# Attention products in blocks of 64 rows, each in its own half of TensorE's array

### What is the reference?

```python
Wh = h @ W
Whc = Wh.reshape(B, C, k, Fd)                     # k = 64
e = leaky(jnp.squeeze(Whc @ a, -1), ALPHA)
blocks = adj.reshape(B, C, k, C, k)[:, idx, :, idx, :]
blocks = jnp.transpose(blocks, (1, 0, 2, 3))
scores = jax.nn.softmax(blocks * e[..., :, None], axis=-1)
out = jnp.einsum('bcij,bcjf->bcif', scores, Whc)
y = leaky(out @ W1 + b1, MLP_ALPHA)
y = leaky(y @ W2 + b2, MLP_ALPHA)
y = y @ W3 + b3
z = y + out
# layernorm of z with ln_g, ln_b; then layernorm(x + z)
```

### What does the change do?

The turned probabilities are copied from `pt_ps` to `pT` by one instruction over all 128 partitions, and `pT` has no zeros. Each tile's attention product becomes two: rows 0 to 63 of x with the 64 x 64 block on partitions 0 to 63, and rows 64 to 127 with the block on partitions 64 to 127. The two write 64 columns each to two different banks of PSUM (`two_ps` spans two banks; `pt_ps` and the first half of `sx_ps` lie in one, the second half in the other). The copy to `sx` puts the columns back in the order of the rows. The setup's transpose of W goes to `pt_ps`, and two memsets are gone.

```diff
--- before.py
+++ after.py
@@ -81,7 +81,7 @@
         prob = [sb(f"prob{i}", [P, TG, BLK]) for i in range(2)]
         psum_ = [sb(f"probsum{i}", [P, TG]) for i in range(2)]
         pinv = [sb(f"probinv{i}", [P, TG]) for i in range(2)]
-        pT = [sb(f"pT{i}", [P, TG, 2, BLK]) for i in range(2)]
+        pT = [sb(f"pT{i}", [P, TG * BLK]) for i in range(2)]
         sx = [sb(f"sx{i}", [P, ROWS]) for i in range(2)]
         y1 = [sb(f"y1_{i}", [P, ROWS]) for i in range(2)]
         y2 = [sb(f"y2_{i}", [P, ROWS]) for i in range(2)]
@@ -96,8 +96,11 @@
         stats = [sb(f"stats{i}", [P, TG, 6]) for i in range(2)]
         o = [sb(f"o{i}", [P, TG, F]) for i in range(RING)]
 
-        pt_ps = ps("pt_ps", [P, 512])
-        sx_ps, y1_ps, y2_ps = ps("sx_ps", [P, 512]), ps("y1_ps", [P, 512]), ps("y2_ps", [P, 512])
+
+
+        two_ps = ps("two_ps", [P, 1024])
+        pt_ps, sx_ps = two_ps[:, 0:256], two_ps[:, 256:768]
+        y1_ps, y2_ps = ps("y1_ps", [P, 512]), ps("y2_ps", [P, 512])
         z_ps = [ps(f"z_ps{i}", [P, TG, F]) for i in range(3)]
 
         own_ps = ps("own_ps", [P, 512])
@@ -208,7 +211,6 @@
             pool.memset(eps[:, :], EPS).then_inc(const_made, 1)
             for i in range(2):
                 pool.memset(moments[i][:, :, :, :], 0.0).then_inc(const_made, 1)
-                pool.memset(pT[i][:, :, :, :], 0.0).then_inc(const_made, 1)
 
             def probabilities(g):
                 if real(g):
@@ -276,11 +278,11 @@
                 then(V.tensor_scalar(wmean[:, j:j + 1], wmean[:, j:j + 1], 1.0 / F, None, op0=ALU.mult))
                 V.tensor_scalar(dst[:, :], src[:, :], wmean[:, j:j + 1], None, op0=ALU.subtract).then_inc(made, 1)
 
-            dve.wait_ge(const_made, 10)
+            dve.wait_ge(const_made, 8)
             dve.wait_ge(wa_loaded, 32)
             V.tensor_scalar(a_wide[:, :], ones_f[:, :], a_sb[:, 0:1], None, op0=ALU.mult).then_inc(a_wide_made, 1)
             dve.wait_ge(W_turned, 1)
-            V.tensor_copy(WT[:, :], sx_ps[:, 0:P]).then_inc(WT_made, 1)
+            V.tensor_copy(WT[:, :], pt_ps[:, 0:P]).then_inc(WT_made, 1)
             dve.wait_ge(wa_done, 1)
 
             def e_sums(g, s):
@@ -454,7 +456,7 @@
             act.dma_start(b3_bc[:, :], everywhere(b3)).then_inc(b3_loaded, 16)
             for dst, src in ((W3_sb, W3), (W2_sb, W2), (b1_sb, column(b1)), (b2_sb, column(b2))):
                 act.dma_start(dst[:, :], src[:, :]).then_inc(w_loaded, 16)
-            act.wait_ge(const_made, 10)
+            act.wait_ge(const_made, 8)
 
             def third_weights():
                 S.activation(W3_copy[:, :], W3_sb[:, :], ACT.Identity, accum_out=W3_sum[:, 0:1]).then_inc(W3_summed, 1)
@@ -485,17 +487,14 @@
             def prob_copy(g):
                 if real(g):
                     wait(act, transposed, g)
-                    for k in range(2):
-                        half = slice(BLK * k, BLK * k + BLK)
-                        last = S.activation(
-                            pT[g % 2][half, :, k, :].rearrange("p (t h) i -> p t h i", h=2),
-                            pt_ps[half, 0:2 * P].rearrange("p (h t i) -> p t h i", h=2, t=2), ACT.Copy)
-                    last.then_inc(pT_made, 1)
+                    S.activation(pT[g % 2][:, :].rearrange("p (t h i) -> p t h i", t=2, h=2),
+                                 pt_ps.rearrange("p (h t i) -> p t h i", h=2, t=2), ACT.Copy).then_inc(pT_made, 1)
 
             def sx_copy(g):
                 if real(g):
                     wait(act, sx_done, g)
-                    S.activation(sx[g % 2][:, :], sx_ps[:, :], ACT.Copy).then_inc(sx_made, 1)
+                    S.activation(sx[g % 2][:, :].rearrange("p (s k i) -> p k s i", k=2, i=BLK),
+                                 sx_ps.rearrange("p (k s i) -> p k s i", k=2, i=BLK), ACT.Copy).then_inc(sx_made, 1)
 
             def hidden_1(g):
                 if real(g):
@@ -575,7 +574,7 @@
             T = nc.tensor
             pe.wait_ge(const_made, 4)
             pe.wait_ge(wa_loaded, 32)
-            T.transpose(sx_ps[:, 0:P], W_sb[:, :], ident[:, :]).then_inc(W_turned, 1)
+            T.transpose(pt_ps[:, 0:P], W_sb[:, :], ident[:, :]).then_inc(W_turned, 1)
             pe.wait_ge(a_wide_made, 1)
             pe.wait_ge(WT_made, 1)
             T.matmul(wa_ps, a_wide[:, :], WT[:, :], start=True, stop=True).then_inc(wa_done, 1)
@@ -599,9 +598,12 @@
                 if real(g):
                     wait_dma(pe, x_loaded, g)
                     wait(pe, pT_made, g)
+
                     for s in range(TG):
-                        last = T.matmul(sx_ps[:, s * P:(s + 1) * P], xt[g % RING][:, s, :],
-                                        pT[g % 2][:, s, :, :].rearrange("p t i -> p (t i)"), start=True, stop=True)
+                        for k in range(2):
+                            half = slice(BLK * k, BLK * k + BLK)
+                            last = T.matmul(sx_ps[:, 256 * k + BLK * s:256 * k + BLK * s + BLK], xt[g % RING][half, s, :],
+                                            pT[g % 2][half, BLK * s:BLK * s + BLK], start=True, stop=True)
                     last.then_inc(sx_done, 1)
 
             def layer_1(g):
```

### What does the profiler show before the change?

One profiled execution on the slowest core, in us unless ns is written; L12 is line 12 of the kernel. 1 busy time (PEld: TensorE's weight loads), 2 busy tenths in 40 slices (PEclk: granted clock), 3 DMA queues, 4 the chain that ended last, 5 costly groups with the idle time before them and its releaser, 6 DMA issues.

```text
span 185.9 us, 4532 instructions
## 1 busy us (share of the span) xinstructions
PE 167.2 (90%) x1009; PEld 125.7 (68%) x1009; DVE 159.4 (86%) x976; ACT 159.2 (86%) x588; POOL 140.7 (76%) x238
## 2 busy tenths in 40 slices
PE   2959899999999999999999999999999999999400
PEld 1335667887777777778777778777777777787200
DVE  1484579999999999999999999999999999877780
ACT  2255699999999999999999999999999999988621
POOL 4233566589888888888888888898888888974633
PEclk9987999999999999999999999999999999999955
DMA  3899867778878657666666666777735111222113
GB/s 101 198 218 210 216 184 203 199 187 228 228 217 228 185 161 204 195 180 179 175 188 185 173 192 190 196 197 202 199 114 150 39 45 55 89 80 63 56 56 113
DMA packets 70075, 30.12 MB, mean 162 GB/s; under 512 B 20000, under 2 KB 70048, under 8 KB 70048
## 3 DMA queue, kind: packets, MB, share of 16 engines
q1 hardware_dynamic: 68480, 29.31, 58.3%
q10 hardware_dynamic: 1568, 0.53, 1.3%
HBM read 21.43 MB, written 8.39 MB: 160 GB/s over the span
## 4 chain that ended last, share of the span: by engine, by line
PE 71%; POOL 11%; issue 6%; ACT 4%; DVE 3%; DMA 2%; SPq 1%; POOLq 0%; DVEq 0%; ACTq 0%
PE y_ps L615 14%; PE sx_ps L603 13%; PE y_ps L610 13%; PE z_ps L631 12%; PE z_ps L625 12%; POOL o L243 5%; POOL u L235 3%; PE pt_ps L593 3%; PE z_ps L620 3%; DMA adj<-in_adj 2%; ACT sq_junk L517 1%; POOL prob L216 1%; ACT y L503 1%; ACT pT L490 1%; POOL score L229 1%
## 5 line engine op out<-in xcount | busy, mean ns | idle before, releaser
L243 POOL TENSOR_SCALAR o<-r,rstd,nmr 128x128 f32<-128x128 f32 x96 | 41.8, 449 | 8.6 <-DVE nmr L348 8.6
L603 PEld LDWEIGHTS sx_ps<-pT,x 128*128 128x128 f32 x256 | 33.7, 193 | 15.9 <-issue 13.4
L235 POOL TENSOR_TENSOR u<-x,b_bc 128x512 f32<-128x512 f32 x32 | 40.8, 1273 | 0.0
L356 DVE SCALAR_TENSOR_TENSOR z_ps<-z_ps,rstd,g_bc 128x128 f32<-128x128 f32 x128 | 36.2, 351 | 0.2
L517 ACT ACTIVATE sq_junk<-z_ps 128x128 f32<-128x128 f32 x128 | 33.7, 277 | 2.9 <-PE z_ps L631 1.7
L615 PE MATMUL y_ps<-y,W_sb 128*128 128x512 f32 x64 | 35.9, 643 | 0.2
L631 PEld LDWEIGHTS z_ps<-W3c,y 128*128 128x128 f32 x256 | 32.5, 191 | 4.7 <-ACT y L509 1.6
L289 DVE CUSTOM_DVE_ANT_0 e_junk<-xe,own_ps 128x128 f32<-128x128 f32 x128 | 34.5, 277 | 1.0 <-PE own_ps L581 0.9
L631 PE MATMUL z_ps<-W3c,y 128*128 128x128 f32 x256 | 33.9, 275 | 1.5 <-ACT y L509 1.5
L603 PE MATMUL sx_ps<-pT,x 128*128 128x128 f32 x256 | 34.2, 277 | 0.5 <-ACT pT L490 0.5
L223 POOL TENSOR_TENSOR score<-adj,e_lk 128x256 f32<-128x256 f32 x32 | 19.6, 612 | 19.0 <-ACT e_lk L483 14.4
(11 more groups left out here) (64 smaller groups left out, 228.5 us busy)
## 6 DMA issues: line engine op xcount, KB each, us to landing
x<-in_x SPq DMA_DIRECT2D x32, 256.0 KB, 3.1
out<-o SPq DMA_DIRECT2D x32, 256.0 KB, 3.2
xe<-in_x SPq DMA_DIRECT2D x63, 128.0 KB, 3.4
adj<-in_adj SPq DMA_DIRECT2D x64, 64.0 KB, 2.8
W_sb<-in_L_gnn_W ACTq DMA_DIRECT2D x3, 64.0 KB, 3.5
xe<-in_x ACTq DMA_DIRECT2D x1, 128.0 KB, 2.8
W_sb<-in_L_gnn_W SPq DMA_DIRECT2D x1, 64.0 KB, 2.0
b_bc<-in_L_gnn_b ACTq DMA_DIRECT2D x1, 64.0 KB, 4.3
```

The costliest lines, as they stand in the source:

```text
L235: pool.tensor_tensor(u[g % 4][:, :, :], xt[g % RING][:, :, :], each_tile(b_bc), ALU.add).then_inc(u_made, 1)
L243: last = pool.tensor_scalar(o[g % RING][:, s, :], r[g % RING][:, s, :], rstd[(g + 1) % RING][:, 1, s:s + 1], nmr[g % RING][:, s:s + 1], op ...
L356: last = V.scalar_tensor_tensor(z_ps[g % 3][:, s, :], z_ps[g % 3][:, s, :], rstd[g % RING][:, 0, s:s + 1], g_bc[:, :], op0=ALU.mult, op1=A ...
L603: last = T.matmul(sx_ps[:, s * P:(s + 1) * P], xt[g % RING][:, s, :], pT[g % 2][:, s, :, :].rearrange("p t i -> p (t i)"), start=True, sto ...
```

### How long did it take before?

| | before |
|---|---|
| median of three runs | 187.28 us |
| the profiled execution, its own time | 187.73 us |
| its span | 185.9 us |
| mean granted TensorE clock, share of full | 0.966 |
| busy: TensorE, its weight loads | 167.2 us (90%), 125.7 us (68%) |
| busy: VectorE, ScalarE, GpSimd | 159.4 us (86%), 159.2 us (86%), 140.7 us (76%) |
| attention products (L603), passes | 256, 277 ns each with their pipeline delay |
| weight loads for them | 256, 193 ns each |
| copies to `pT` (L490) | 64, 378 ns each |
| copy `sx_ps` to `sx` (L498), 100 to 150 us | 11, 585 ns each |

### What was expected?

TensorE was taken to bound the steady part. Partial overlap of the half products would add 0.41 us a group to the attention, 13 us in all, on about 187 us: 200 us, range 186 to 214.

### Did it help?

Change in run time: +4.7%.

| | before | after |
|---|---|---|
| median | 187.23 us (4 runs, 187.14 to 187.84) | 195.75 us (4 runs, 195.33 to 197.2) |
| ratio to before, 95% interval | 1 | 1.0466 [1.0429, 1.0504] |
| the profiled execution, its time and span | 187.73, 185.9 us | 195.33, 193.5 us |
| mean granted TensorE clock | 0.966 | 0.962 |
| passes of the attention products | 256 | 512 |

The kernel is slower by 4.7%, 8.5 us. First the page of the kernel after, its spans and busy times and two of its groups of instructions.

A forecast was written before the change was run, and what follows sets the result against it.

The forecast's parts named there:

- TensorE sets the pace: Steady part: waits are TensorE alone, so any change to the attention's 0.89 us comes 32 times, less what other engines withhold.
- The 12 us that ScalarE no longer works: On ScalarE one copy of pT replaces two of 378 ns: 0.38 us a group or 12 us, buying nothing in steady part.
- The gain at the start: Group 0's copies of pT lie on the way to the first product, so perhaps 0.4 us is gained.
- A load costs as much as streaming 128 columns: Attention passes: loads start 0.11 us apart, so the shorter 64-column stream doesn't pay for twice the loads.
- halves loading in turn: Attention products: array halves load one after the other, 16 x 0.11 = 1.76 us a group, 28 us more in all: 215.
- The halves would overlap only in part: Attention products: each half gets its two passes in succession, so about 1.3 us a group, 0.41 more, 13 us in all.
- Passing between whole and half array: TensorE switching between whole and half array: pays "a little", no figure, named only where halves load at the same time.
- the case of full overlap: Attention products: halves load at the same time, 8 x 0.11 = 0.88 us a group, as now; kernel stays near 187.
- The way to a faster kernel: Halves fully side by side, shorter 64-row load: attention about 0.45 us, VectorE limits gain to 6 us, 182 us; faster 0.17.

### Why was the prediction right, and where it was not?

**The main cause.** Dividing the attention products made TensorE go from whole-array to half-array products and back once in each of 32 groups, and this passage costs 0.25 us: 0.09 on the way in, 0.05 in the first step, 0.11 on the way out, the period of a group growing from 4.94 to 5.19 us. With the products made over the whole array again and everything else of the change kept, the kernel took 187.2 us; with the bias product moved between the half products, one more passage each way in 30 groups and no more work, it took 206.0 us, 0.34 us for each. In the steady part TensorE was the only engine without a pause, before and after, so all of it shows: 0.25 us in 32 groups is 8.0 us, and the kernel went from 187.23 us to 195.75. The Trainium skill says in TensorEngine Tiling (Array Packing), Key Properties: "Changing tiling mode (not just tile) drains the TensorE". This trace agrees as far as it goes, with the gaps of 0.09 us in and 0.10 us out and with no load made ahead across either.

**TensorE sets the pace, so that what happens to the attention products counts in full: right.** In the steady part the chain of waits is TensorE alone in both traces. The 12 us that ScalarE no longer works bought nothing in the steady part: the kernel with whole-array products and the single copy stands at 0.998 [0.9961, 1.0] of before. The gain at the start, put at 0.4 us, measured 0.38 us from the turning of the probabilities to the first attention. That attention began 0.6 us earlier in all, but the other 0.2 us came from an input transfer that landed at 7.05 us, before at 7.26. That landing varies: in four more kernels with the single copy it was at 7.35 to 7.78 us, and their first attention began at 12.15 to 12.77 us, where the kernel before had 12.34.

**A load costs as much as streaming 128 columns, so the shorter stream gains nothing: right.** Products of 64 columns over the whole height took 1.73 us for 16 passes (put at 1.76), and the kernel 215.0 us, the time that was forecast for halves loading in turn. Half products that stream 128 columns cost only 0.05 us a group more than with 64. What isn't shown is that the load is what a pass waits for, as no kernel had a shorter load to compare. In the Trainium skill, TensorE: Matmul & The Clock Gate, section LDWEIGHTS, a load's time goes by its columns and not by its rows. The trace agrees: 191 ns on record with 64 rows, 193 with 128.

**The halves would overlap only in part, since each gets its two passes in succession, 1.3 us a group: wrong.** This is the step that failed, and it carried the whole 13 us. The passes of the kernel after start in pairs, the loads too, and behind the first step a pair takes the 0.11 us that one pass took before. So 16 passes take the time of eight: the overlap is full, where the prediction had it half. The attention took 1.04 us, not 1.3, and what it takes above 0.89 belongs to the passage.

**Passing between whole and half array was named as "a little", and only beside the case of full overlap, near 187 us: mis-sized.** In the sum for 200 us it was nothing, and it was the cost itself, 0.25 us a group or 8 us. The two errors, 0.41 us for missing overlap that isn't there and 0 for a passage that costs 0.25, partly cancel. So it is by luck that 200 us lay only 4 us off and that the range, 186 to 214, held: the kernel became slower as forecast, but by the term that the sum had left out. The right sum was in reach: full overlap gives 0.88 us for the passes, and what remained was to price the passage.

**The way to a faster kernel, 182 us, by a load of 64 rows that is shorter than one of 128: did not happen.** Full overlap, its first condition, was there; the second was not, since the loads are equally long (191 and 193 ns) and a pair of passes takes 0.11 us, as one pass did.

### What carries over to other kernels?

Dividing a product over halves of the array can pay only if a pass is bound by something that the division makes shorter. Here the step stayed at 0.11 us whatever its stream, which fits a pass bound by its weight load; twice the passes ran at twice the rate, and the inside came out even. Then count the bursts: each time the array goes from whole to half and back costs 0.25 to 0.34 us here, with bursts of 16 passes and of 8, so half products want to stand together in few long bursts; no run here tried bursts longer than one group's. And a relief for an engine that the chain doesn't pass through (12 us of ScalarE) is not an offset to a loss on the one that it does.

### What did the runs show of the hardware?

- Weight loads of half products begin two at a time (two at 102.70 us, 16 within 0.97 us), and so do the passes; in this form TensorE makes 16 fp32 passes of 64 columns in 1.04 us where over the whole array they need 1.73.
- The passage is paid partly by the product behind it, which wasn't touched: the bias product after the half products took 0.32 us for 0.22, an fp32 product of eight passes in that place 1.09 us for 0.89. A part of the price is the load that isn't made ahead: the first step behind a passage lasts 0.16 us with 64 columns and 0.21 us with 128, as a load of 0.11 us and the stream in turn would, where later steps last 0.11 us. What fills the gaps of 0.09 and 0.10 us at the two borders was not taken apart.
- Half products that write one PSUM bank each, one of them shared with the turned probabilities, showed no cost of their own inside a burst: its steps behind the first are 0.11 us, as before.
